# Shared-expert units moved between the stages of a two-FFN macaron layer, and weight casts moved with them

### Which function is being tuned?

```python
# per core: x is 2048 x 1024; E=64 experts, 8 chosen per token, H=256; 2 shared experts, HS=2048
x = x + 0.5 * ffn(layernorm(x))
x = x + attention(layernorm(x))      # landmark attention, 64 landmarks
x = x + 0.5 * ffn(layernorm(x))

def ffn(u):
    probs = softmax(u @ router_w + router_b)
    tw, ti = top_k(probs, 8);  tw = tw / sum(tw)
    routed = sum over e of cw[e] * (silu(u @ w1[e] + b1[e]) @ w2[e] + b2[e])
    shared = sum over the 2 shared experts of silu(u @ sw1 + sb1) @ sw2 + sb2
    return routed + shared
```

### What does the change do?

- First FFN: no unit beside the normalising and one instead of two beside each routing step (32), 176 beside the tiles, 48 beside combining as before.
- Second FFN: 64 beside routing as before, 80 beside the tiles, 112 beside combining.
- Casts: 9 after the first top 8 is done, 7 and 4 in the attention, 12 after the second top 8 is done. The GpSimd queue waits for VectorE's top 8 ahead of the 9 and of the 12.
- Combining and the shared experts' additions now order themselves by who last wrote that part of x. The output of a token tile is stored after both.
- The constants load ahead of x, the shared weights after x; three memsets go from VectorE to GpSimd.

```diff
@@ make_plan
-        for it in pending[:2]:
-            plan.append(it)
-            if it[2] == 3:
-                cast(CASTS_AFTER.get(it[1], 0))
+        plan.extend(pending[:2])
@@ ffn(f)
             plan.append(("LOG", f, g))
-            for u in rest[:8]:
-                unit(u)
             plan.append(("TOP", f, g))
-            for u in rest[8:16]:
-                unit(u)
-            rest = rest[16:]
-        per = 2
+        plan.append(("CASTS", f))
+        cast(9 if f == 0 else 12)
+        per = 1 if f == 0 else 2
...
-        last = rest[-48:] if f in (0, 1) else []
+        last = rest[-(112 if f else 48):]
...
+        gone, finished = 0, []
...
-                if n % 2 == 1 and last:
+                if f == 0 and n % 2 == 1 and last:
                     unit(last.pop(0))
+                while f == 1 and gone < len(last) * (n + 1) // 128:
+                    unit(last[gone])
+                    gone += 1
+                    if last[gone - 1][1:3] == (1, 3) and last[gone - 1][4:] == (3, 1):
+                        finished.append(last[gone - 1][3])
+                while finished and finished[0] * 32 + 31 <= n:
+                    plan.extend(("OUT", 4 * finished[0] + i) for i in range(4))
+                    finished.pop(0)
@@ attention and start
-        cast(6)
+        cast(7)
...
-        cast(6)
+        cast(4)
...
-        cast(6)
...
-        cast(6)
     plan.append(("LOAD",))
+    plan.append(("XIN",))
     plan.extend(sw(*range(NSW)))
-    plan.append(("XIN",))
-    cast(3)
@@ VectorE
-                    if c % TOPK == 0:
-                        e.wait_ge(dve_s2, n2(f, 3, t // 4, t % 4, 1))
-                    else:
-                        e.wait_ge(dve_cb, n)
+                    for sm, v in x_before[it]:
+                        e.wait_ge(sm, v)
@@ GpSimd
+                    e.memset(view(W1O, 16384), 0.0).then_inc(pool_ms, 1)
+                    e.memset(view(0, 14336), 0.0).then_inc(pool_ms, 1)
+                    e.memset(view(SWO + 32768, 8192), 0.0).then_inc(pool_ms, 1)
...
+                elif k == "CASTS":
+                    e.wait_ge(dve_top, 4 * it[1] + 4)
@@ SyncE
+                elif k == "OUT":
+                    t = it[1]
                     e.wait_ge(dve_cb, 128 + t * 8 + 8)
+                    e.wait_ge(dve_s2, n2(1, 3, t // 4, t % 4, 1))
                     e.dma_start(out=x_out[t * 128:t * 128 + 128, :], in_=xt(t)).then_inc(d_out, 16)
```

### What does the profiler show before the change?

One profiled execution on the slowest core, in us unless ns is written; L12 is line 12 of the kernel. 1 busy time (PEld: TensorE's weight loads), 2 busy tenths in 40 slices (PEclk: granted clock), 3 DMA queues, 4 the chain that ended last, 5 costly groups with the idle time before them and its releaser, 6 DMA issues.

```text
span 3580.4 us, 52128 instructions; the slowest of 8 cores (3479.5 to 3580.4 us)
## 1 busy us (share of the span) xinstructions
PE 2436.5 (68%) x17734; PEld 1377.3 (38%) x17734; DVE 1379.9 (39%) x1953; ACT 977.7 (27%) x1689; POOL 1196.4 (33%) x1191
## 2 busy tenths in 40 slices
PE   3679656776677776746078735476788889988641
PEld 1334224444454444412033312233455556655220
DVE  3325421222223232378622324163233334433677
ACT  1221112333233333311022212111344444444100
POOL 1000013333343443376400000000444545555676
PEclk9778776778888898978589866688899999999886
DMA  9319248888788899798997993911788888788899
GB/s 203 54 33 114 31 88 189 205 224 205 197 216 216 215 218 224 196 286 290 242 113 92 120 121 58 121 34 24 223 277 269 251 257 274 268 261 266 268 315 303
DMA packets 209096, 676.68 MB, mean 189 GB/s; under 512 B 66219, under 2 KB 66795, under 8 KB 189520
## 3 DMA queue, kind: packets, MB, share of 16 engines
q0 software_dynamic: 144160, 447.23, 60.9%
q1 hardware_dynamic: 64688, 226.11, 16.4%
HBM read 1058.68 MB, written 284.16 MB: 375 GB/s over the span
## 4 chain that ended last, share of the span: by engine, by line
DMA 37%; PE 37%; DVE 10%; issue 10%; ACT 3%; POOL 2%; another core or an unknown queue 1%; DVEq 0%; SPq 0%; ACTq 0%; POOLq 0%
PE p L492 34%; DMA y_dram<-arena 20%; DMA arena<-w,widx 7%; DMA arena<-y_dram,sidx 6%; PE p L506 3%; DMA u_dram<-arena 3%; DVE arena L979 2%; DVE st L823 2%; POOL arena L467 1%; DVE x_sb L988 1%; DMA arena<-u_dram,tidx 1%; ACT uT L720 1%; ACT arena L756 1%; DVE arena L955 1%
## 5 line engine op out<-in xcount | busy, mean ns | idle before, releaser
L492 PE MATMUL p<-arena 128*128 128x128 bf16 (+5 forms) x10392 | 1431.7, 296 | 499.9 <-DVE arena L979 151.1
L492 PEld LDWEIGHTS p<-arena 128*128 128x128 bf16 (+2 forms) x10392 | 808.6, 105 | 1113.8 <-issue 827.5
L979 DVE COPY arena<-p 128x512 f32<-128x512 f32 x764 | 493.6, 685 | 1029.1 <-DMA y_dram<-arena 690.5
L506 PE MATMUL p<-cbf_sb,arena 128*128 128x128 bf16 x3440 | 308.9, 242 | 414.4 <-DVE arena L847 333.4
L492 PE MATMUL p<-uT,arena 128*128 128x512 bf16 x2048 | 529.5, 416 | 1.8 <-ACT arena L741 1.7
L756 ACT ACTIVATE arena<-p,b1sel 128x128 bf16<-128x128 f32 x764 | 239.4, 364 | 1006.6 <-PE p L492 979.6
L443 POOL DMA_INDIRECT arena<-u_dram,tidx x382 | 383.6, 1004 | 381.3 <-PE p L506 247.0
L425 POOL DMA_DIRECT2D arena<-sw x128 | 71.1, 580 | 1028.4 <-PE p L492 1028.3
L506 PEld LDWEIGHTS p<-cbf_sb,arena 128*128 128x128 bf16 x3440 | 247.3, 109 | 433.2 <-issue 432.6
L748 ACT COPY arena<-p 128x1024 bf16<-128x1024 bf16 x382 | 386.7, 1012 | 76.3 <-PE p L506 75.6
L467 POOL DMA_INDIRECT arena<-y_dram,sidx x256 | 342.2, 1337 | 175.7 <-DVE x_sb L988 69.2
(11 more groups left out here) (104 smaller groups left out, 731.4 us busy)
## 6 DMA issues: line engine op xcount, KB each, us to landing
y_dram<-arena SPq DMA_DIRECT2D x382, 512.0 KB
wbf<-w POOLq DMA_DIRECT2D x32, 2048.0 KB, 80.1
arena<-sw POOLq DMA_DIRECT2D x128, 256.0 KB
x_sb<-x SPq DMA_DIRECT2D x4, 2048.0 KB, 36.2
u_dram<-arena SPq DMA_DIRECT2D x32, 256.0 KB, 4.2
out<-x_sb SPq DMA_DIRECT2D x16, 512.0 KB, 8.2
arena<-u_dram,tidx POOLq DMA_INDIRECT x382
arena<-y_dram,sidx POOLq DMA_INDIRECT x256, 13.7
```

The costliest lines, as they stand in the source:

```text
L492: return e.matmul(out=out, lhsT=lhsT, rhs=rhs, start=start, stop=stop, skip_group_check=True)
L506: ins = e.transpose(out=dst[:, dk * 128:dk * 128 + 128], in_=src[:, dk * n:dk * n + n], identity=idn)
L979: e.tensor_copy(out=yt[n % 2][:, dc * 512:dc * 512 + 512], in_=p01[:, dc * 512:dc * 512 + 512]).then_inc(dve_y, 1)
```

### How long did it take before?

| what | before |
|---|---|
| median of 3 runs | 3646.75 us (3582.05 to 3650.1) |
| profiled execution, its own time | 3582.05 us |
| its span, slowest core | 3580.4 us |
| PE / DVE / ACT / POOL busy | 68% / 39% / 27% / 33% |
| chain that ended last | DMA 37%, PE 37%, DVE 10%, issue 10% |
| of it, stores of y to DRAM | 20% |
| DMA moved | 676.68 MB, mean 189 GB/s |

### Did it help?

New time over old: 0.9437, so faster.

| | before | after |
|---|---|---|
| median of 12 runs each | 3581.6 us (3563.09 to 3657.22) | 3381.74 us (3354.66 to 3441.49) |
| ratio, 95% interval | | 0.9437, 0.9397 to 0.9477 |
| PE / DVE / ACT / POOL busy | 68 / 39 / 27 / 33% | 71 / 40 / 29 / 36% |
| mean DMA rate, bytes moved | 189 GB/s, 676.68 MB | 200 GB/s, 676.71 MB |

The account below looks back on a forecast made before the run. It took TensorE as nearly full ahead of the first tiles, DMA as bounding those tiles and TensorE the second combining. Terms -235 +60 -80 +20 -40 +105 = -170 us from 3582 give about 3412; forecast 3430, range 3340 to 3520.

Parts of the forecast that it names:

- The price of a unit: Shared unit of eight 512-column matmuls at 0.416 us each: 3.3 us a unit, somewhat less at full clock.
- the combining of the second FFN: Second FFN's combining becomes bound by TensorE: 112 units at 3.1 us, near 345 us against 227; plus 105 us.
- The start: Ahead of the first tiles, 96 units or about 300 us leave a nearly full TensorE; 235 us off.
- The first tiles: First FFN's expert tiles, bound by DMA: TensorE's idle quarter holds most of the 96 units; plus 60 us.
- The attention: Attention keeps 11 of 24 casts; VectorE waited 110.7 us there for u_dram stores; 80 us off.
- The second routing: The 12 casts placed beside the second routing about fill its 215 us: plus 20 us.
- The second tiles: Second FFN's tiles: 64 units leave, but stores of y would limit next, so only 40 us go.

### Why the direction and the size held, and where the sum did not

**The main cause.** Ninety-six shared units of the first FFN left its normalising and routing, which they made longer, for its expert tiles, where TensorE had room. With the first FFN alone as before (64 units beside normalising and 64 beside routing, 8 casts there), the kernel ran at 0.9789 of before, and with the whole change at 0.9417. By stages, this undoing made the normalising 139 us longer, the routing 36, and the first tiles 56 us shorter: 119 us net. Of the 139, 111 are the units' alone: so much longer was the normalising with only the units put back, while the tiles were 47 us shorter. For the routing the shares of units and casts aren't separated. The forecast had named the leaving units as the main term, and they were.

**The price of a unit was wrong, and it was the step that failed.** A shared unit is eight 512-column matmuls. The forecast multiplied the recorded length of one, 0.416 us on average, by 8 and got 3.3 us a unit, or 3.1 at a fuller clock. But the records of consecutive matmuls overlap, so their lengths don't add up to time. In the timeline of the changed kernel:

```profile
3199.67 9.23 PE L507 MATMUL p<-uT,arena 128*128 128x512 bf16 x42
3210.04 6.20 PE L507 MATMUL p<-arena 128*128 128x512 bf16 x28 [1.14 <-ACT arena L756]
```

42 matmuls in 9.23 us are 0.22 us each, 1.8 us a unit. The same group has a mean of 406 ns and a busy time of 517.4 us for 2048 matmuls, 0.25 us each. In the kernel before, too, the two numbers of that row disagreed: 529.5 us of busy time for 2048 matmuls are 0.26 us each, beside a mean of 416 ns. The Trainium skill, "TensorE: Matmul & The Clock Gate", section "Step-by-step: what each phase is for", gives about 216 ns between back-to-back 512-column matmuls, since the drain of one overlaps the next; the trace agrees, with 0.22 us.

From its 3.1 us a unit the forecast had the combining of the second FFN become bound by TensorE and grow by 105 us (its own figures, 345 us against 227, would give 118). It grew by 24. TensorE was busy 209.47 of 265.60 us there for all 112 units, while DMA had a share of 0.95. With the split of before (48 units) put back alone, combining was 24 us shorter and the tiles 23 us longer, and the span median was 3333.8 against 3334.6 us. This part of the change is neutral within the noise.

**The start**, forecast at -235 us because 96 units leave a TensorE called nearly full (it was busy 161 of 200 us and 136 of 195, so 81 and 70%), gave -167: 27 by an earlier beginning, 109 in normalising, 31 in routing. The 27 us come from the new order of the first loads and the moved memsets, for which the forecast had no term: with these put back alone the first statistics started 27 us later. The mechanism for the rest was right; the term was too large because 96 units were priced at about 300 us. At 1.8 us they are 173. In the normalising TensorE's busy time fell from 166 to 46 us (medians over the cores) for 64 units, 1.9 us each, and 109 of these 120 us came off the stage.

**The first tiles**, forecast at +60, gave +44. TensorE was busy 691 us of this stage before and 819 us after (medians over the cores): 128 us more for 96 units, 1.3 us each. That is less than 1.8, and the granted clock of the stage rose from 0.86 to 0.90. The idle part, 308 of 999 us, did hold them.

**The attention**, forecast at -80, gave -98. Its cause is shown: VectorE's wait for the u_dram stores fell from 110.7 to 3.1 us, and with 12 casts put back into the attention it was 81.1 us and the stage 60 us longer. The other 38 us of the 98 aren't settled: that run had 23 casts in the stage where the kernel before had 24, and before the change the cores themselves ran from 470 to 530 us, with a median of 499 on cores 4 to 7, which would make the gain 81.

**The second routing**, forecast at +20 because the 12 casts beside it would about fill it, gave +3, and the rest came just behind it. During the routing no load of shared weights was waited for (DMA share 0.15 before, 1.00 after). But the last of the 12 casts landed 221 us after its issue, past the routing's end, and the first gather of the tiles stood behind it on the queue: from its issue to the first matmul on it 21.7 us passed, against 4.5 before and 4.9 with the 12 casts put back into the attention. So the 12 casts did cost about 20 us, 17 of them in the tiles.

**The second tiles**, forecast at -40, gave -23, with these 17 us inside. With the 64 units put back alone they were 23 us longer. That TensorE's load didn't set the stage was right; the wait for stores of y stayed, 270.0 us before and 224.8 us after.

**The sum** was -170 and the measured change about -200. Two misses of opposite sign nearly cancelled: the gain at the start was forecast 68 us too large, and the loss in combining 81 us too large. That the total fell inside the range is therefore partly luck.

### What carries over to other kernels?

Price pipelined matmuls by the group's busy time divided by its count, or by a run of the timeline divided by its matmuls, never by the mean length of one. Move independent work out of a stage whose own chain is short and into one where TensorE waits for DMA: here 96 units, with the casts beside them moved too, came out of the start for 140 us and went into the tiles for 44. Before putting a bulk copy on a queue, list every load issued behind it on that queue and ask when its data is needed: beside a routing that had its weights nine casts held up no shared weights, beside one that needed new ones the stage took 360 us where it took 197 without them, and twelve casts that outlasted a routing delayed the first gather behind them by 17 us.

### What did the runs show of the hardware?

- A queue holds a small load back by all of the bulk copies ahead of it. Six weight loads were issued behind nine 2 MB casts; the ninth cast landed 169.0 us after its issue, TensorE could use the weights 173 us after theirs, and had by then stood 155.8 us. The Trainium skill, "DMA: Bandwidth & Descriptors", section "Two DMAs through the same engine are not ordered", says that descriptors within one queue of one engine start in order while they may overlap; what this trace shows fits that, at some 19 us a cast.
- Casts also hold back stores on another queue: the 0.25 MB stores of u are issued by SyncE, and in the attention VectorE waited up to 42.5 us for one while casts ran, and at most 0.8 us when the casts had landed.
- The 512-column matmuls took 0.23 us each at a granted clock of 1.00, the 2.4 GHz level (16 in 3.63 us). After the 155.8 us of standing the clock was 0.50, the 1.2 GHz level, and one was recorded at 621 ns (median of 16) instead of 379. More work raised the clock: combining with 48 units had 0.71, with 112 units 0.90.
